# Offsets and mask logits copied by ScalarE, GELU by blocks of rows, and a residual added by TensorE

### What is the reference?

```python
# L1: offsets and mask
x1 = depthwise_conv(x, dw_w) + dw_b
x1 = (x1 - mu) / sqrt(var + LN_EPS) * ln_g + ln_b          # over the channels
x1 = gelu(x1, approximate=False)
offset = x1 @ off_w + off_b                                 # 16 groups x 9 points x 2
mask = softmax((x1 @ mask_w + mask_b).reshape(N, H, W, 16, 9), -1)
out = bilinear_samples(xproj, offset, mask)                 # 9 weighted points per pixel and group
return out @ out_w + out_b
# L2: the end
fmap = agg.reshape(...)                                     # 512 channels x H x W
return w_out @ fmap + b_out[None, :, None, None]            # and x + ... around it
```

### What was edited?

ScalarE copies a half tile's offsets and logits, as they are, from PSUM to SBUF (`copy_offsets`); the hats, the shift of the mask by its maximum (now of a whole tile at once) and the exponential read that copy. `project` waits for the copy alone, and its places, those of the shift and of the exponential move by a step or less. The products of `by_row` get a buffer of their own (`terms`). GELU is cut into 8 blocks of 7 rows, two behind each of four window pairs, in place of 7 interleaved tiles behind one. In `project_windows` the residual is multiplied by the identity into the same accumulation, and ScalarE evicts the sum with the bias (`windows_added`), in place of VectorE. The group statistics follow two q later, and with them all that comes after (`GN_Q` rises by 2).

```diff
+STAT_LAG = 6
-GN_Q = AGG_Q + 17
+GN_Q = AGG_Q + 13 + STAT_LAG
...
             def project_windows(i, nb):
                 pe.wait_ge(ag_s.sem, ag_s.at(i, 2 * nb + 2))
                 pe.wait_ge(y2_s.sem, y2_s.at(i, nb))
+                nc.tensor.matmul(ps[:, 2, 0:WS * SLOT], ident, xb_win[:, :, nb, :, :].rearrange("c X Y j -> c j X Y"),
+                                 start=True, stop=False)
                 for m in range(4):
-                    mm = nc.tensor.matmul(ps[:, 2, 0:WS * SLOT], wout[:, m, :], ag[:, m, :], start=(m == 0), stop=(m == 3))
+                    mm = nc.tensor.matmul(ps[:, 2, 0:WS * SLOT], wout[:, m, :], ag[:, m, :], start=False, stop=(m == 3))
...
             def sample_tiles(n, i):          # TensorE
+                        if dy == 0 and c + 1 < TR:
+                            project(n, c + 1, 1)
                         if s < TR * SHIFTS - 1:
                             sum_taps(n, c, dy)
-                        if dy == 1 and c + 1 < TR:
-                            project(n, c + 1, 1)
...
-                        elif dy == 3 and c + 2 < TR:
+                        elif dy == 4 and c + 2 < TR:
                             project(n, c + 2, 0)
...
-                elif s == BC_AT + TWO:
-                    act.wait_ge(ln_y.sem, ln_y.at(n))
-                    for y in range(TR):
-                        nc.scalar.activation(y1g[:, y].rearrange("c t (a b) -> c t a b", a=TY), x1c_tile[:, y], ACT.Gelu,
-                                             bias=lnb, scale=lng).then_inc(y1_g.sem, 1)
+                elif BC_AT < s <= BC_AT + TWO:
+                    act.wait_ge(ln_y.sem, ln_y.at(n, min(2 * (s - BC_AT), TR)))
+                    for a in range(2 * (s - 1 - BC_AT), 2 * (s - BC_AT)):
+                        nc.scalar.activation(y1g[:, :, :, a * TX:(a + 1) * TX].rearrange("c y t b -> c y b t"),
+                                             x1c[:, a * TR * W:(a + 1) * TR * W].rearrange("c (y b t) -> c y b t", y=TR, t=T4),
+                                             ACT.Gelu, bias=lnb, scale=lng).then_inc(y1_g.sem, 1)
...
+            def copy_offsets(n, c, half):
+
+                act.wait_ge(of_p.sem, of_p.at(n, 2 * c + half + 1))
+                if c:
+                    act.wait_ge(rw_s.sem, rw_s.at(n, c))
+                else:
                     act.wait_ge(y1_g.sem, y1_g.at(n))
+                nc.scalar.activation(by_half(offsets_of(c)[0][0:PT, :], half),
+                                     ps[0:PT, off_bank(c):off_bank(c) + 2, 0:OFFS].rearrange("p t (q g) -> p q t g", g=G1),
+                                     ACT.Copy).then_inc(of_c.sem, 1)
...
+            def windows_added(i, nb):
+                act.wait_ge(y2_p.sem, y2_p.at(i, nb + 1))
+                nc.scalar.activation(xb_win[:, :, nb, :, :],
+                                     ps[:, 2, 0:WS * SLOT].rearrange("c (j X Y) -> c X Y j", j=WS, X=NWY),
+                                     ACT.Identity, bias=bout).then_inc(y2_s.sem, 1)
...
+            def shift_mask(n, c):
+
+                logits = logits_of(c)
+                dve.wait_ge(of_c.sem, of_c.at(n, 2 * c + 2))
+                ownm.step(V.tensor_reduce(mx1[0:PT, :], logits.rearrange("p (q n) -> p n q", q=P9), AX.X, ALU.max))
+                V.tensor_tensor(logits.rearrange(by_tap, q=P9), logits.rearrange(by_tap, q=P9), per_pixel(mx1), ALU.subtract
+                                ).then_inc(ms_s.sem, 1)
...
-                elif 0 <= q - AGG_Q - 4 < 2 * WS and (q - AGG_Q) % 2 == 0:
-                    nb = (q - AGG_Q - 4) // 2
-                    dve.wait_ge(y2_p.sem, y2_p.at(i, nb + 1))
-                    xv = xb_win[:, :, nb, :, :]
-                    owne.step(V.scalar_tensor_tensor(xv, ps[:, 2, 0:WS * SLOT].rearrange("c (j X Y) -> c X Y j", j=WS, X=NWY),
-                                                     bout, xv, ALU.add, ALU.add))
-                    dve.sem_inc(y2_s.sem, 1)
+                elif 0 <= q - AGG_Q - STAT_LAG < 2 * WS and (q - AGG_Q - STAT_LAG) % 2 == 0:
+                    nb = (q - AGG_Q - STAT_LAG) // 2
+                    dve.wait_ge(y2_s.sem, y2_s.at(i, nb + 1))
                     owne.mark(V.bn_stats(mvs[:, 2, nb, :], xb_rows[:, nb]))
```

More of the change, by code:

```diff
@@ L58 @@
 ACT_MAIN = 14
-DVE_PRE, DVE_MAIN, DVE_BLK, DVE_END = 6 + 8 * DW_BLOCKS, 112, 69, 46
+DVE_PRE, DVE_MAIN, DVE_BLK, DVE_END = 6 + 8 * DW_BLOCKS, 105, 69, 39
 def dw_first(s):
@@ L172, in build @@
         HATS = 9 * HN
-        BLOCK_B = 2 * 8 * QW + NH * NTOK + 2 * NH * SLOT + 2 * INNER + 4 * NH
+        BLOCK_B = 2 * 8 * QW + NH * NTOK + 2 * NH * SLOT + 2 * INNER + 4 * NH + 960
         CB_AT, Y1_AT = IMG + PIX, IMG
@@ L221, in build @@
         dc = cv(T4 * PT)
+        terms = cv(3 * HN)
         mx1, sx1, rx1 = (sb(f"softmax_{k}", [C, N64])[:, :] for k in ("max", "sum", "over_sum"))
@@ L317, in build @@
         bc_p, ln_y = sig("rows_psum", CHUNKS), sig("ln_normed", CHUNKS)
-        y1_g = sig("gelu_tiles", TR)
-        of_p, of_s = sig("off_psum", 2 * TR), sig("mask_shifted", 2 * TR)
-        of_h, mk_e, ht_s = (sig(k, 2 * TR) for k in ("off_read", "mask_exp", "hats"))
+        y1_g = sig("gelu_rows", TY)
+        of_p, of_c, of_h, ht_s = (sig(k, 2 * TR) for k in ("off_psum", "off_copied", "off_read", "hats"))
+        ms_s, mk_e, rw_s = (sig(k, TR) for k in ("mask_shifted", "mask_exp", "mask_in_hats"))
         k_z, k_s = sig("taps_zeroed", TR), sig("tap_rows_built", 3 * TR)
@@ L668, in taken @@
                 elif OFF_AT <= s < OFF_AT + 2:
-                    pe.wait_ge(of_h.sem, of_h.at(n, s - OFF_AT + 1))
-                    pe.wait_ge(of_s.sem, of_s.at(n, s - OFF_AT + 1))
+                    pe.wait_ge(of_c.sem, of_c.at(n, s - OFF_AT + 1))
             def in_bank5(s):
@@ L741, in before5 @@
                 elif OFF_AT <= s < OFF_AT + 2:
-                    pe.wait_ge(y1_g.sem, y1_g.at(n, 1))
+                    pe.wait_ge(y1_g.sem, y1_g.at(n))
                     project_bias(1, 5)
@@ L863, in project @@
             def project(n, c, half):
-                pe.wait_ge(y1_g.sem, y1_g.at(n, c + 1))
-                pe.wait_ge(of_h.sem, of_h.at(n, 2 * c + half))
-                pe.wait_ge(of_s.sem, of_s.at(n, 2 * c + half))
+                pe.wait_ge(y1_g.sem, y1_g.at(n))
+                pe.wait_ge(of_c.sem, of_c.at(n, 2 * c + half))
                 project_bias(0, 6)
@@ L1104, in before_first @@
                         own.turn(n, ACT_MAIN)
-                    read_offsets(n, 0, s - 1 - OFF_AT)
+                    copy_offsets(n, 0, s - 1 - OFF_AT)
+                elif s == OFF_AT + 3:
+                    exp_mask(n, 0)
             def before_last(s, n):
@@ L1122, in before_last @@
                 elif OFF_AT < s <= OFF_AT + 2:
-                    exp_mask(n, 0, s - 1 - OFF_AT)
                     hats(n, 0, s - 1 - OFF_AT)
-                elif s == BC_AT + TWO:
-                    act.wait_ge(ln_y.sem, ln_y.at(n))
-                    for y in range(TR):
-                        nc.scalar.activation(y1g[:, y].rearrange("c t (a b) -> c t a b", a=TY), x1c_tile[:, y], ACT.Gelu,
-                                             bias=lnb, scale=lng).then_inc(y1_g.sem, 1)
+                elif BC_AT < s <= BC_AT + TWO:
[4 more added lines that the diff above has]
+                                             ACT.Gelu, bias=lnb, scale=lng).then_inc(y1_g.sem, 1)
             def gather(i, b):
@@ L1209, in hats_of, with hats @@
                 return [by_half(hat[0:PT, k, :, :].rearrange("p c n -> p (c n)"), half) for k in range(3)]
[L1211 to L1215, removed]
-                    act.wait_ge(y1_g.sem, y1_g.at(n))
+            def copy_offsets(n, c, half):
[3 more added lines that the diff above has]
+                else:
+                    act.wait_ge(y1_g.sem, y1_g.at(n))
+                nc.scalar.activation(by_half(offsets_of(c)[0][0:PT, :], half),
+                                     ps[0:PT, off_bank(c):off_bank(c) + 2, 0:OFFS].rearrange("p t (q g) -> p q t g", g=G1),
+                                     ACT.Copy).then_inc(of_c.sem, 1)
+            def hats(n, c, half):
+                h, offs = hats_of(n, c, half), by_half(offsets_of(c)[0][0:PT, 0:2 * HN], half)
+                act.wait_ge(of_c.sem, of_c.at(n, 2 * c + half + 1))
                 act.wait_ge(k_s.sem, k_s.at(n, 3 * c))
-                offs = ps[0:PT, off_bank(c):off_bank(c) + 2, 0:2 * P9 * G1].rearrange("p t (q g) -> p q t g", g=G1)
                 nc.scalar.activation(h[1], offs, ACT.Abs)
@@ L1221, in read_offsets, with exp_mask @@
                 nc.scalar.activation(h[0], offs, ACT.Relu, scale=-1.0).then_inc(of_h.sem, 1)
-            def hats(n, c, half):
-                h, om = hats_of(n, c, half), offsets_of(c)[0]
                 act.wait_ge(of_h.sem, of_h.at(n, 2 * c + half + 1))
-                own.step(nc.scalar.activation(by_half(om[0:PT, 0:2 * HN], half), h[1], ACT.Relu, bias=neg1[0:PT, :],
```

(45 more changed lines are left out.)

### What does the profiler show before the change?

How to read it: one execution, slowest core, us unless ns; L and a number is a source line. 1 busy time by engine, 2 the same in 40 slices (tenths; PEclk the granted TensorE clock), 3 DMA queues, 4 the chain that set the end, 5 groups by cost and what they waited for, 6 DMA issues and landing times.

```text
span 10792.5 us, 288961 instructions
## 1 busy us (share of the span) xinstructions
PE 8769.2 (81%) x124030; PEld 4760.4 (44%) x124030; DVE 7397.8 (69%) x9080; ACT 3634.9 (34%) x5874; POOL 191.5 (2%) x254
## 2 busy tenths in 40 slices
PE   5468888887888888788888878888887888888786
PEld 5324444353444435344343544434354443535344
DVE  2477676768666776776677677677867767786763
ACT  0024333242333424333342433324243332424332
POOL 0000000000000000000000000000000000000000
PEclk7579888888978899898989889898898989989898
DMA  4001101111110111111011110101111010111101
GB/s 105 6 12 35 43 21 40 35 34 37 40 42 19 42 36 35 38 39 40 22 42 34 36 39 27 45 27 44 29 41 39 24 45 29 46 28 42 40 21 51
DMA packets 230314, 391.72 MB, mean 36 GB/s; under 512 B 25200, under 2 KB 166480, under 8 KB 221776
## 3 DMA queue, kind: packets, MB, share of 16 engines
q1 hardware_dynamic: 229008, 372.66, 12.6%
HBM read 192.47 MB, written 130.55 MB: 30 GB/s over the span
## 4 chain that ended last, share of the span: by engine, by line
PE 56%; DVE 26%; issue 11%; ACT 5%; DMA 1%; DVEq 0%; SPq 0%; ACTq 0%; POOL 0%; POOLq 0%
PE ps L880 9%; PE ps L683 7%; PE ps L748 7%; PE ps L781 4%; PE ps L756 4%; DVE arena L1685 3%; PE ps L797 3%; PE ps L980 3%; DVE arena L1662 3%; DVE arena L1668 3%; DVE arena L1745 3%; PE ps L970 3%; PE ps L705 2%; PE ps L770 2%; DVE arena L1782 1%
## 5 line engine op out<-in xcount | busy, mean ns | idle before, releaser
L880 PE MATMUL ps<-arena,ident 64*64 64x512 f32 x5600 | 1946.0, 734 | 797.8 <-DVE arena L1685 768.7
L882 PE MATMUL ps<-arena,ident 48*64 48x512 f32 x5600 | 1951.3, 735 | 0.9 <-issue 0.6
L1685 DVE TENSOR_TENSOR arena<-arena 112x2560 f32<-112x2560 f32 x560 | 1573.8, 2817 | 50.4 <-PE ps L882 50.4
L880 PEld LDWEIGHTS ps<-arena,ident 64*64 64x64 f32 x5600 | 531.4, 158 | 1903.4 <-issue 1891.3
L748 PE MATMUL ps<-arena,wqk 128*128 128x400 f32 x2048 | 961.3, 594 | 166.4 <-DVE arena L1791 119.0
L1776 DVE COPY arena<-ps 128x400 f32<-128x400 f32 x512 | 293.3, 573 | 856.5 <-PE ps L748 855.3
L683 PE MATMUL ps<-vp,convw 128*128 128x448 f32 x2016 | 819.9, 550 | 23.6 <-ACT vp L1293 23.6
L1668 DVE TENSOR_TENSOR arena<-arena 112x576 f32<-112x576 f32 x1008 | 764.1, 758 | 34.9
L781 PE MATMUL ps<-ident,arena 128*128 128x128 f32 x4096 | 619.7, 300 | 204.0 <-ACT arena L1221 56.6
L797 PE MATMUL ps<-arena 64*64 64x33 f32 x32768 | 674.0, 234 | 96.0 <-issue 58.0
L756 PE MATMUL ps<-wv,arena 128*64 128x256 f32 x4096 | 647.1, 441 | 107.0 <-ACT arena L1164 95.7
(11 more groups left out here) (286 smaller groups left out, 12229.8 us busy)
## 6 DMA issues: line engine op xcount, KB each, us to landing
windows_out<-arena SPq DMA_DIRECT2D x1024, 100.0 KB
arena<-windows_out SPq DMA_DIRECT2D x224, 256.0 KB, 4.1
arena<-windows_out SPq DMA_DIRECT2D x224, 192.0 KB, 3.4
arena<-in_wqk SPq DMA_DIRECT2D x16, 2048.0 KB, 8.5
arena<-in_x_t SPq DMA_DIRECT2D x16, 1568.0 KB, 10.4
arena<-in_x SPq DMA_DIRECT2D x16, 1568.0 KB, 7.4
arena<-arena SPq DMA_DIRECT2D x32, 784.0 KB
out_x<-xb SPq DMA_DIRECT2D x112, 224.0 KB, 2.0
```

What stands on the lines that cost most here:

```text
L880: nc.tensor.matmul(ps[half, 3, :], ident[0:SLOT, 0:SLOT], prod[0:SLOT, ring(c, dy), dx, :], start=(s < 2), stop=(s >= TAPS - 2), skip_grou ...
L882: mm = nc.tensor.matmul(ps[half, 4, :], ident[SLOT:PT, SLOT:], prod[SLOT:PT, ring(c, dy), dx, :], start=(s < 2), stop=(s >= TAPS - 2), ski ...
L1685: V.tensor_tensor(prod[0:PT, ring(c, dy), :, :].rearrange("p k (n e) -> p k n e", e=CG), taps.to_broadcast([PT, SHIFTS, N64, CG]), for_tap ...
```

### How fast was the old version?

| | before |
|---|---|
| median of three executions | 10787.02 us (10726.73 to 10800.67) |
| the profiled execution, its own time | 10794.42 us |
| its span in the profile | 10792.5 us |
| TensorE busy | 8769.2 us (81%) |
| VectorE busy | 7397.8 us (69%) |
| ScalarE busy | 3634.9 us (34%) |
| mean granted TensorE clock | 0.865 |
| chain that ended last | PE 56%, DVE 26%, issue 11%, ACT 5%, DMA 1% |

### Did it help?

New time over old: 1.0096, so slower.

The changed kernel took 10873.32 us (median of 7 runs, 10846.05 to 10896.47), the kernel before 10763.54 us on the same chips. The ratio is 1.0096, 95% interval [1.0074, 1.0118]: the change made the kernel 0.96% slower, some 6.5 us for each of the 16 images (0.0096 x 10787.02 / 16).

A forecast was written before the change was run, and what follows sets the result against it. The prediction took TensorE to set the pace in most of each image. Per image, 3 + 3.7 + 3 + 4 - 5.6 = 8.1 us gained, 130 us in all, gave 10655 us, range 10480 to 10800.

The forecast's parts named there:

- identity product: In front of the last projection: a fifth product costing 0.80 us, seven times per image, 5.6 us lost on saturated TensorE.
- offset copies: Per image, 3.7 us gained in the first tile's chain and 3 us from VectorE's waits for offsets in PSUM.
- GELU in blocks, with the clock: Around the GELU tiles: 3 us per image from hiding some GELU, 4 us if TensorE holds its clock through shorter stalls.
- the GELU lump in the chain: Seven GELU tiles where the chain follows ScalarE for 5.47 us; eight blocks hide some, credited 3 us per image.
- near half: TensorE's clock around the GELU lump, 0.73 between 5500 and 5594 us; shorter stalls may hold it, credited 4 us.
- The table loads: On ScalarE, GELU and exponentials taking turns: about six more table loads of 1283 ns per image.
- The copies at the first tile: VectorE's maximum and ScalarE's three reads before the next transposes become one copy of about 1 us: 3.7 us gained per image.
- The copies in the sampling stage: VectorE's 320.3 us of waits for offsets in PSUM, mostly where TensorE is the limit: 3 us credited per image.
- VectorE's relief: At the last projection VectorE loses the eviction; called worth little because TensorE is saturated there.
- The later normalisation: Third normalisation one step later, part of the slower case costing some 5 us per image with the identity products.
- strongest way to the other side: Table loads, longer ScalarE work, low clock, later normalisation, identity products: 5 us per image lost, 10870 us; slower by over 1%: 0.12.

### Why was the prediction wrong?

The kernel became 0.96% slower (ratio 1.0096), where 1.2% faster was forecast. **The main cause is the identity product**: without it, and with all the rest of the change, the kernel took 10767.64 us, ratio 0.9968 to the kernel before. The rest of the change comes to about nothing, because the copies cost what GELU in blocks gains: GELU in blocks alone gave a ratio of 0.9902, GELU with the offset copies and the reordering around them 1.0003. So the copies, at 1.01%, cost nearly as much as the product, at 1.28%; the whole change without the copies was not run. Measured against the forecast it is the copies that went wrong most.

The traces divide an image's time in three: the window stage (from the first exponential of the attention windows to VectorE's first sampling product), the sampling stage (to the last of its 35 products) and the gap to the next image. The terms in microseconds per image, a ratio's hundredth being 6.7 us (10787.02 / 16 / 100):

| term | forecast | measured (differences of ratios) |
|---|---|---|
| GELU in blocks, with the clock | 3 + 4 gained | 6.6 gained (0.98%) |
| offset copies | 3.7 + 3 gained | 6.8 lost (1.01%) |
| identity product | 5.6 lost | 8.6 lost (1.28%) |
| rest of the residual part | none | 2.4 gained (0.35%, inside the noise) |
| sum | 8.1 gained | 6.4 lost |

- **GELU and the clock: the sum right, the split not shown.** The forecast credited 3 us to the GELU lump in the chain and 4 to a higher clock; the blocks alone brought 6.6 together. The lump of 5.47 us left the chain. The clock in the 94 us around it was 0.87 in the changed kernel in place of 0.73, but only part of such a rise belongs to the blocks: averaged over the window stage of 15 images it was 0.874 before, 0.890 with the blocks alone and 0.924 in the changed kernel. The forecast called 0.73 "near half". It is a mean: in the kernel before, the clock was at full level ahead of the lump, TensorE did nothing during it, and the 30 us at half level come a little later, with TensorE at work.

```profile
5540.00:5548.00 8.00, 7.82 (x228) 5.61 (x220) 6.15 (x9) 5.80 (x7) 0.00 (x0) 1.00 0.10 30
5548.00:5554.00 6.00, 0.00 (x0) 0.00 (x0) 1.30 (x3) 6.00 (x7) 0.00 (x0) 0.80 0.11 34
5562.00:5592.00 30.00, 26.55 (x370) 15.26 (x369) 10.34 (x16) 10.87 (x21) 1.44 (x1) 0.50 0.05 15
```

- **The table loads: right.** The forecast named about six more per image. The traces count 315 where there were 225, six more for each of 15 images, 1283 ns each. The Trainium skill, "ScalarE activation tables: per-element evaluation and per-set limits", section "What a function is on this engine", states the same 1283 ns for one load; the trace agrees.
- **The copies at the first tile: right in mechanism.** The forecast took 3.7 us off the chain there, as one copy replaces VectorE's maximum and three reads by ScalarE. The path from projection to the next transposes shrank from 2.85 us to about 1 us, and the window stage became 6.5 us shorter when the copies were added to the GELU blocks, more than the 3.7 us forecast.
- **The copies in the sampling stage: the step that failed.** The forecast took VectorE's 20 us of waiting per image for offsets in PSUM as something that could only be reduced, and credited 3 us. That wait did fall (from 292.5 to 91.6 us in all when the copies were added to the GELU blocks). But TensorE's wait for VectorE's products rose from 765.2 to 902.6 us, a wait of TensorE for the copies appeared (72.5 us), and sampling stage and gap together became 13.7 us per image longer. So the step from VectorE's wait to a gain in time is what had no ground: two engines that hand work to each other through two buffers each had a wait for the other, and the change moved the waits. The granted clock in the sampling stage fell as well, from 0.887 with GELU in blocks alone to 0.866 with the copies added.
- **Which of the reorderings does it is open.** In the changed kernel, putting TensorE's projection of the second half behind the first sums of a tile instead of ahead of them, and that of the first half back to its old step, gave a ratio of 1.0107, and moving the second copy to a later place in ScalarE's list gave 1.0107 too, so neither gained anything. In the first of these VectorE's wait for the copies grew from 202.0 to 364.0 us, in the second to 246.4. Not tried: the projection of the second half a step later, where the kernel before has it, the softmax shift of a half tile at a time, and the exponential at its old step.
- **The identity product: right in mechanism, wrong in size.** It was sized at 0.80 us, a quarter of the four dense products next to it. From its start to that of the next product it took 1.66 to 1.76 us in the trace, where the dense ones took 0.75 to 0.80, because its moving operand is one row of each window, read with a step of 7 elements. Read densely its instructions took 643 ns in place of 1006 at the median, and the kernel's ratio fell from 1.0096 to 1.0031. The other half of the price stayed with the dense product: 0.63%, or 4.2 us per image, where the forecast had 5.6 us. Seven strided products are at least 11.6 us of TensorE per image (7 x 1.66), of which 8.6 us reached the end. The Trainium skill, "Advanced Engine Details and Errata", section "Memory Cachelines", has a penalty for accesses that each fall on a new 16-byte line of SBUF; a step of 7 float32 elements is 28 bytes, and the trace agrees, with 1006 ns at the median against 643.
- **VectorE's relief was worth little, as forecast**: it is busy 59.1 us less in all, and without the identity product the residual part as a whole (ScalarE's eviction and the later normalisation) gained 0.35% at most, which is inside the noise.
- **The later normalisation was named only as a risk.** Alone on the kernel before it costs 1.5% (1.0154), but in the changed kernel taking it back gained nothing (1.0149 in place of 1.0096, intervals that overlap). It isn't the cause here, and a price found in one order of the work could not be carried to the other.

The forecast's strongest way to the other side ended at 10870 us, and 10873.32 was measured, but that is luck in the main. It rested on table loads and ScalarE's longer work keeping the clock low, and on the later normalisation. The clock rose instead, from 0.865 to 0.872 in all, the loads did not keep GELU in blocks from gaining 1%, and taking the normalisation back gained nothing; only the identity products were a cause. Nor did the range reach to that 10870.

The range (10480 to 10800 us) was too narrow for a sum of five terms of which each was an estimate of 3 to 6 us per image: one of the wrong sign and one mis-sized by half moved the end by 16 x 16.5 us = 264 us (6.7 + 6.8 for the copies, 3.0 for the product). Two figures of the forecast were loose without changing this: an image takes some 634 us in the loop and not about 600, and 8.1 us for each of 16 images takes 10787 us to 10657.

### What carries over to other kernels?

Before a product with the identity takes over an addition, look how its operand lies in memory and take the price from a product with the same access, not from its dense neighbour; in a kernel whose stretch around it has TensorE busy 94% of the time (79.75 of 85 us), three quarters of that price arrived at the end (8.6 of 11.6 us per image). A wait between two engines that exchange buffers is only worth what the partner can use: check that the partner's own wait falls, too, before crediting it. And time the parts of a change separately: the blocks of GELU alone were 1% faster (10676.47 us, ratio 0.9902), and the parts around them hid it.

### What did the runs show of the hardware?

- A float32 product of 448 columns whose moving operand has a step of 7 elements took 1006 ns per instruction at the median and 972 at the least, a dense one in the same place 643 and 538: 1.6 times as long at the median, 1.8 times at the least.
- The granted clock of a stretch is a mean of two levels, 1.2 and 2.4 GHz. In the kernel before, it was 1.00 from 5540 to 5548 us with TensorE busy for 7.82 of 8 us, then TensorE did nothing for 6 us while ScalarE had its 5.47 us of GELU, and from 5562 to 5592 us it was 0.50 with TensorE at work again. Over 94 us that made 0.73; in the changed kernel, with GELU in blocks and the copies, it was 0.87. No run here separates what each pause of TensorE does to the clock.
- Ninety more table loads of ScalarE (315 against 225) did not keep the kernel with GELU in blocks alone from being 1.0% faster.
